# A recurrent scan on one core: keys of eight steps written at once, four buffers for beta and query, GpSimd's products ordered block by block

**Trace summary.** How to read it: one execution, slowest core, us unless ns; L and a number is a source line. 1 busy time by engine, 2 the same in 40 slices (tenths; PEclk the granted TensorE clock), 3 DMA queues, 4 the chain that set the end, 5 groups by cost and what they waited for, 6 DMA issues and landing times.

```text
span 797.5 us, 18008 instructions
## 1 busy us (share of the span) xinstructions
PE 651.3 (82%) x6171; PEld 544.9 (68%) x6171; DVE 603.9 (76%) x1002; ACT 411.6 (52%) x1038; POOL 517.3 (65%) x417
## 2 busy tenths in 40 slices
PE   7799999999999979458777787777888777970796
PEld 5477677666667657358777777777777777770796
DVE  3476667666766655989999999999999999640574
ACT  2476777767776734324444444444444444420554
POOL 1367777777777741647788888888888886007244
PEclk9899999999999999778999999999999999965899
DMA  4011111111111590000000000000000000222331
GB/s 165 21 36 34 33 33 33 27 33 33 33 33 33 108 141 2 0 0 1 1 1 0 0 0 0 0 0 0 0 0 0 0 0 0 106 106 99 96 91 49
DMA packets 27045, 26.90 MB, mean 34 GB/s; under 512 B 5152, under 2 KB 25120, under 8 KB 26640
## 3 DMA queue, kind: packets, MB, share of 16 engines
q1 hardware_dynamic: 25520, 22.99, 11.8%
q0 software_dynamic: 1504, 3.62, 1.3%
HBM read 18.44 MB, written 8.17 MB: 33 GB/s over the span
## 4 chain that ended last, share of the span: by engine, by line
PE 42%; DVE 35%; issue 13%; POOL 5%; DVEq 2%; DMA 1%; ACT 1%; POOLq 0%; SPq 0%; ACTq 0%
DVE P L1052 9%; DVE pair L1069 8%; DVE pair L1078 7%; PE bank L370 7%; PE bank L346 5%; PE bank L386 5%; PE pair L359 4%; PE bank L330 4%; PE bank L452 3%; DVE S L1059 2%; POOL sorted_dram L853 2%; PE bank L389 2%; PE bank L348 2%; DVE dlt L1064 2%; POOL A L773 1%
## 5 line engine op out<-in xcount | busy, mean ns | idle before, releaser
L452 PE MATMUL bank<-P,cst 128*128 128x128 f32 x1024 | 153.6, 298 | 82.7 <-DVE P L1052 82.7
L452 PEld LDWEIGHTS bank<-P,cst 128*128 128x128 f32 x1024 | 132.5, 202 | 94.4 <-DVE P L1052 94.4
L820 POOL TENSOR_TENSOR A<-S,now 128x1024 f32<-128x1024 f32 x64 | 122.3, 1912 | 72.4 <-DVE S L1059 47.9
L829 POOL TENSOR_TENSOR QP<-S,now 128x1024 f32<-128x1024 f32 x64 | 150.4, 2370 | 1.3 <-PE bank L466 0.8
L608 ACT ACTIVATE rowf<-pair,nmx 128x257 f32<-128x257 f32 x256 | 118.0, 474 | 24.7 <-DVE nmx L897 24.7
L897 DVE TENSOR_REDUCE nmx<-pair 128x2 f32<-128x514 f32 x128 | 82.7, 687 | 62.3 <-PE pair L359 62.2
L757 POOL TENSOR_TENSOR rowf<-rowf,rinv 128x1028 f32<-128x1028 f32 x64 | 121.6, 1900 | 6.3 <-DVE rinv L913 6.3
L466 PE MATMUL bank<-QP,cst 128*128 128x128 f32 x1024 | 120.2, 273 | 2.0 <-POOL QP L829 1.4
L661 ACT ACTIVATE pair<-pair 128x1024 f32<-128x1024 f32 x64 | 64.6, 1009 | 106.0 <-DVE pair L1078 103.0
L466 PEld LDWEIGHTS bank<-QP,cst 128*128 128x128 f32 x1024 | 117.3, 188 | 2.3 <-POOL QP L829 1.6
L1059 DVE SCALAR_TENSOR_TENSOR S<-pair,wown,SP 128x1024 f32<-128x1024 f32 x64 | 82.0, 1281 | 2.9 <-ACT pair L661 1.1
(11 more groups left out here) (170 smaller groups left out, 1078.6 us busy)
## 6 DMA issues: line engine op xcount, KB each, us to landing
ctxr<-in_ctxT_dram SPq DMA_DIRECT2D x64, 129.0 KB, 2.1
sorted_in<-sorted_dram SPq DMA_DIRECT2D x23, 129.0 KB, 2.0
sorted_dram<-cst SPq DMA_DIRECT2D x2, 1472.0 KB, 16.0
S<-in_w_dram SPq DMA_DIRECT2D x1, 2048.0 KB, 8.1
xcn<-in_w_dram SPq DMA_DIRECT2D x1, 2048.0 KB, 7.9
out_dram<-cst SPq DMA_DIRECT2D x1, 1472.0 KB, 15.7
cst<-in_cst_dram SPq DMA_DIRECT2D x1, 1343.0 KB, 8.2
x<-in_xT_dram SPq DMA_DIRECT2D x4, 256.0 KB, 4.9
```

The lines of the kernel that those rows point to most:

```text
L452: last = mm(part, C("minus"), P1[:, g, :, m:m + 4], start=(m == 0), stop=(m == N_ST - 4))
L820: pool.tensor_tensor(A[:, g, :, :], S[:, pos % 2, g, :, :], now[:, pos % 2, g, :].unsqueeze(2).to_broadcast([128, N_ST, N_ST]), ALU.mult). ...
L829: pool.tensor_tensor(QP[:, pos % 2, g, :, :], S[:, (pos + 1) % 2, g, :, :], now[:, pos % 2, 2:3, :].to_broadcast([128, N_ST, N_ST]), ALU.m ...
```

**Starting point.**

| What | Value |
|---|---|
| Median of three runs | 800.26 us (799.29 to 804.2) |
| The profiled execution: its own time | 799.57 us |
| The profiled execution: its span | 797.5 us |
| Busy: TensorE, VectorE, ScalarE, GpSimd | 651.3, 603.9, 411.6, 517.3 us |
| Scan: first and last start of L1052's line | 334.65 us, 662.01 us |
| VectorE busy from 380 to 500 us, from 500 to 600 us | 116.72 of 120 us, 98.30 of 100 us |
| One step in the middle (L1052, 526.30 to 536.55 us) | 10.25 us |
| One step at the opening (L1052, 347.06 to 359.08 us) | 12.02 us |
| Granted TensorE clock, 340 to 360 us and 500 to 600 us | 0.76 and 1.00 |

**Computes.**

```python
def step(S, inp):
    logits_t, k_t, v_t, beta_t, q_t = inp
    ...
    kn = k_t / (jnp.linalg.norm(k_t, axis=-1, keepdims=True) + 1e-06)
    retrieved = jnp.einsum('bnij,bnj->bni', S, kn)
    delta = v_t - retrieved
    outer = delta[..., :, None] * kn[..., None, :]
    S_upd = jnp.tanh(beta_t[..., None] * S + outer)
    w = uw[..., None, None]
    S_new = (1.0 - w) * S + w * S_upd
    Sq = jnp.einsum('bnij,bj->bni', S_new, q_t)
```

**Modification.** The keys of eight steps are written by two instructions of 128x256 (one per block) at the start of each group of eight steps, in place of one of 128x64 in every step. VectorE's loop body becomes eight steps, with the first eight in straight code. The tile `now` gets four buffers in place of two, so the copies wait for the query product of three steps earlier and not of one; ScalarE's and GpSimd's loop bodies become four steps. GpSimd's order in a step was A of block 0, A of block 1, QP of block 0, QP of block 1; it becomes A of block 0, QP of block 0, A of block 1, QP of block 1.

```diff
-        now = sb("now", [128, 2, 3, N_ST])
+        now = sb("now", [128, 4, 3, N_ST])
...
             def beta_query(t, pos):
-                if pos >= 2:
-                    act.wait_ge(qp_ok, 2 * t - 2)
+                if pos >= 4:
+                    act.wait_ge(qp_ok, 2 * t - 6)
...
-            def beta_state(t, pos):
+            def beta_state(t, pos, g):
                 pool.wait_ge(step_in, 2 * t + 2)
+                pool.wait_ge(st_ok, 2 * t + g + 1)
+                if pos >= 1:
+                    pool.wait_ge(arg_ok, 2 * t + g - 1)
+                pool.tensor_tensor(A[:, g, :, :], S[:, pos % 2, g, :, :],
+                                   now[:, pos % 4, g, :].unsqueeze(2).to_broadcast([128, N_ST, N_ST]),
+                                   ALU.mult).then_inc(bs_ok, 1)
+
+            def query_state(t, pos, g):
+                pool.wait_ge(st_ok, 2 * t + g + 3)
+                if pos >= 2 and g == 0:
+                    pool.wait_ge(sq_mm, t - 1)
+                pool.tensor_tensor(QP[:, pos % 2, g, :, :], S[:, (pos + 1) % 2, g, :, :],
...
+            def step(t, pos):
                 for g in range(G2):
...
+                    if pos < T - 1:
+                        beta_state(t + 1, pos + 1, g)
+                    query_state(t, pos, g)
...
-            def keys(t, pos):
-                v.tensor_tensor(bank[0][:, pos % 2 * 64:pos % 2 * 64 + 64].rearrange("p (g j) -> p g j", g=G2),
-                                rowf[:, bass.ds(t, 1), 0:64].rearrange("p o (g j) -> p (o g) j", g=G2),
-                                nrm3[:, bass.ds(G2 * t, G2)].unsqueeze(2).to_broadcast([128, G2, N_ST]),
-                                ALU.mult).then_inc(knp_ok, 1)
+            def keys(i):
+                for g in range(G2):
+                    v.tensor_tensor(bank[0][:, :].rearrange("p (t g j) -> p t g j", t=8, g=G2)[:, :, g, :],
+                                    rowf[:, bass.ds(8 * i, 8), g * N_ST:(g + 1) * N_ST],
+                                    nrm3[:, bass.ds(8 * G2 * i, 8 * G2)].rearrange("p (t g) -> p t g", g=G2)[:, :, g:g + 1]
+                                    .to_broadcast([128, 8, N_ST]), ALU.mult).then_inc(knp_ok, 1)
...
-            def step(t, pos):
-                state_keys(t, pos, 0)
+            def step(t, pos, i):
+                if pos % 8 == 0:
+                    keys(i)
+                state_keys(t, pos, 0, i)
                 if pos >= 1:
                     blend(t - 1, pos - 1, 1)
-                if pos < T - 1:
-                    keys(t + 1, pos + 1)
-                state_keys(t, pos, 1)
+                state_keys(t, pos, 1, i)
...
-            for t in range(4):
-                step(t, t)
-            with dve.Fori(2, T // 2 - 1) as i:
-                for u in range(2):
-                    step(2 * i + u, 4 + u)
-            for t in range(T - 2, T):
-                step(t, t)
+            for t in range(8):
+                step(t, t, 0)
+            with dve.Fori(1, T // 8) as i:
+                for u in range(8):
+                    step(8 * i + u, 8 + u, i)
```

More of the change, by code:

```diff
@@ L652, in beta_query @@
             def beta_query(t, pos):
-                if pos >= 2:
-                    act.wait_ge(qp_ok, 2 * t - 2)
-                nc.scalar.copy(now[:, pos % 2, 0:2, :], BT[:, bass.ds(t, 1), :, :].rearrange("p o g i -> p (o g) i")).then_inc(step_in, 1)
-                nc.scalar.copy(now[:, pos % 2, 2:3, :], rowf[:, bass.ds(t, 1), 192:224]).then_inc(step_in, 1)
+                if pos >= 4:
+                    act.wait_ge(qp_ok, 2 * t - 6)
+                nc.scalar.copy(now[:, pos % 4, 0:2, :], BT[:, bass.ds(t, 1), :, :].rearrange("p o g i -> p (o g) i")).then_inc(step_in, 1)
+                nc.scalar.copy(now[:, pos % 4, 2:3, :], rowf[:, bass.ds(t, 1), 192:224]).then_inc(step_in, 1)
             def tanh(t, g):
@@ L677, in _ @@
             beta_query(0, 0)
-            for t in range(2):
+            for t in range(4):
                 step(t, t)
-            with act.Fori(1, T // 2 - 1) as i:
-                for u in range(2):
-                    step(2 * i + u, 2 + u)
-            for t in range(T - 2, T):
+            with act.Fori(1, T // 4 - 1) as i:
+                for u in range(4):
+                    step(4 * i + u, 4 + u)
+            for t in range(T - 4, T):
                 step(t, t)
@@ L812, in _ @@
             pool.wait_ge(prep_ok, 1)
-            def beta_state(t, pos):
+            def beta_state(t, pos, g):
                 pool.wait_ge(step_in, 2 * t + 2)
-                for g in range(G2):
[L817 to L831, removed]
-            def step(t, pos):
-                if pos < T - 1:
-                    beta_state(t + 1, pos + 1)
-                query_state(t, pos)
@@ L838, in _ @@
-            beta_state(0, 0)
-            for t in range(2):
+                pool.wait_ge(st_ok, 2 * t + g + 1)
[9 more added lines that the diff above has]
+                pool.tensor_tensor(QP[:, pos % 2, g, :, :], S[:, (pos + 1) % 2, g, :, :],
+                                   now[:, pos % 4, 2:3, :].to_broadcast([128, N_ST, N_ST]),
+                                   ALU.mult).then_inc(qp_ok, 1)
@@ L840, in _ @@
+            def step(t, pos):
+                for g in range(G2):
+                    if pos < T - 1:
+                        beta_state(t + 1, pos + 1, g)
+                    query_state(t, pos, g)
+            for g in range(G2):
+                beta_state(0, 0, g)
+            for t in range(4):
                 step(t, t)
[L841 to L844, removed]
+            with pool.Fori(1, T // 4 - 1) as i:
+                for u in range(4):
+                    step(4 * i + u, 4 + u)
@@ L1037, in flat, with state_keys @@
                 return ap.rearrange("p i j -> p (i j)")
-            def keys(t, pos):
-                v.tensor_tensor(bank[0][:, pos % 2 * 64:pos % 2 * 64 + 64].rearrange("p (g j) -> p g j", g=G2),
-                                rowf[:, bass.ds(t, 1), 0:64].rearrange("p o (g j) -> p (o g) j", g=G2),
-                                nrm3[:, bass.ds(G2 * t, G2)].unsqueeze(2).to_broadcast([128, G2, N_ST]),
-                                ALU.mult).then_inc(knp_ok, 1)
+            def keys(i):
+                for g in range(G2):
+                    v.tensor_tensor(bank[0][:, :].rearrange("p (t g j) -> p t g j", t=8, g=G2)[:, :, g, :],
+                                    rowf[:, bass.ds(8 * i, 8), g * N_ST:(g + 1) * N_ST],
+                                    nrm3[:, bass.ds(8 * G2 * i, 8 * G2)].rearrange("p (t g) -> p t g", g=G2)[:, :, g:g + 1]
+                                    .to_broadcast([128, 8, N_ST]), ALU.mult).then_inc(knp_ok, 1)
             def key_rows(pos, g):
-                c = pos % 2 * 64 + g * N_ST
+                c = pos % 8 * 64 + g * N_ST
                 return bank[0][:, c:c + N_ST].unsqueeze(1).to_broadcast([128, N_ST, N_ST])
-            def state_keys(t, pos, g):
-                dve.wait_ge(knp_ok, t + 1)
+            def state_keys(t, pos, g, i):
+                dve.wait_ge(knp_ok, 2 * i + g + 1)
                 dve.wait_ge(st_ok, 2 * t + g + 1)
@@ L1093, in step @@
                 argument(t, 1)
-            keys(0, 0)
-            for t in range(4):
-                step(t, t)
-            with dve.Fori(2, T // 2 - 1) as i:
-                for u in range(2):
-                    step(2 * i + u, 4 + u)
-            for t in range(T - 2, T):
-                step(t, t)
+            for t in range(8):
[3 more added lines that the diff above has]
+                    step(8 * i + u, 8 + u, i)
             blend(T - 1, T - 1, 1)
```

**Effect.** The edit cost 2.5% of the run time.

The changed kernel takes 819.3 us, the median of six runs (817.56 to 824.15), beside 800.67 us for the kernel before on the same chips (six runs). The ratio is 1.025, with a 95% interval of 1.0214 to 1.0285: slower. The profiled execution has a span of 817.5 us; before it was 797.5 us.

The account below looks back on a forecast made before the run. VectorE's row of instructions was taken to bound the scan at 10.25 us a step; 0 to 2 us lost plus new keys of 2.6 less 0.2 us gave +2.4 to +4.4 us on 800.3: 803.0 us, range 798.5 to 806.5.

Parts of the forecast that it names:

- VectorE sets the pace, and only what lengthens its row counts: Scan: VectorE, busy 98.30 of 100 us, sets the 10.25 us step; only shortening or lengthening its row of instructions counts.
- Taking the key out of each step gains nothing, since it filled a wait for the blend: Each scan step: removing the key instruction gains 0 to -0.06 us, so 0 to 2 us are lost in 32 steps.
- A new key instruction takes 0.42 us, so the four pairs cost 2.6 us: Keys ahead of block 0's product: 256 columns take 0.42 us, 0.33 after overlap; eight are 2.6 us, less 0.2 us.
- the sum had been +2.4 to +4.4 us: Whole kernel: lost key fill, 0 to 2 us, plus new keys, 2.6 less 0.2 us, against 800.3 us.
- Neither the buffers nor GpSimd's new order is worth time: Scan: GpSimd's A of block 0 starts 0.7 us sooner, block 1's about 0.7 us later; neither is worth time.
- It comes out clearly slower if TensorE's clock stays down for more steps: Opening steps: TensorE's clock kept down five more steps, 8.9 us more, 812 us; slower by over 1%: 0.06.

**Why the prediction missed.**

The change cost 18.6 us. The main cause is that VectorE's new key instructions ("keys" below), which read two SBUF operands, are held until the GpSimd instruction beside them ends: 3.80 us for a pair that takes 0.76 us when GpSimd is idle, three times, and TensorE's clock falls while it waits for them. With GpSimd made to wait for the keys the kernel took 803.31 us and not 819.3; with one of the two operands moved to PSUM, and no wait changed, 805.39 us. The Trainium skill, "SBUF — State Buffer", section "Who interferes with whom", states this: a VectorE instruction with two SBUF inputs contends with a GpSimd instruction that reads SBUF, whoever starts first keeps the shared pair of ports for the whole instruction, and the other is blocked. The traces agree, to the ends of the instructions: in the changed kernel the two keys of the third group end 0.3 us behind GpSimd's two products, and in the version with an operand in PSUM both run inside one GpSimd product in 0.75 us.

**"VectorE sets the pace, and only what lengthens its row counts": right for an ordinary step, not for all.** An ordinary step stayed at 10.2 us. In the steps at a low clock TensorE set the pace: behind the third group's keys VectorE waited 1.85 us for TensorE's sums. Such steps hold 6.6 us of the loss.

**"Taking the key out of each step gains nothing, since it filled a wait for the blend": right in mechanism.** From the product of block 0 to that of block 1 it is 2.58 us without the key and 2.61 us with it. That is a gain of 0.03 us, and not a loss of up to 0.06, about 1 us in all. The 1.39 us from blend to product was that of the last step only: in the loop without keys it is 1.32 us, and the blend itself starts 0.03 us sooner.

**"A new key instruction takes 0.42 us, so the four pairs cost 2.6 us": the step that failed.** It took the duration of an operation by its columns, as if it ran alone, and put what GpSimd does beside it at nothing. The duration holds for the first pair, whose two keys both start before GpSimd's product (0.76 us, 0.67 us from the first key to the product). The three pairs in the loop stand where GpSimd is multiplying state by beta and then by the query, and cost 3.7 us each, 11.1 us in all; about 2 us of that are the keys' own time, as forecast, and about 9 us the hold. With the hold taken away, by GpSimd's wait or by the operand in PSUM, a step with keys is 0.66 us longer than others, and the kernel is 0.5% and 0.6% slower than before: by the medians +4.4 and +6.3 us, where the sum had been +2.4 to +4.4 us.

**"Neither the buffers nor GpSimd's new order is worth time": wrong as to the order.** The old key instruction, which reads two SBUF operands too (528.79 us in the trace of before), fell into the 1.05 us in which GpSimd was idle between its two products of state and beta:

```profile
525.99 1.91 POOL L820 TENSOR_TENSOR A<-S,now 128x1024 f32<-128x1024 f32 x1 [0.73 <-ACT now L656]
...
528.95 1.91 POOL L820 TENSOR_TENSOR A<-S,now 128x1024 f32<-128x1024 f32 x1 [1.05 <-DVE S L1059]
```

The new order puts the query product there. With four buffers, the new order and the old keys the kernel took 827.98 us (one run), 29 us more than before, and the key of 64 columns took 0.95 us (median) and not 0.22. With the new keys, two buffers and the old order it took 807.02 us, 8.1 us more than before: there only the first key of a pair is held, 2.23 us a pair. The keys of eight steps thus take away part of the harm that the new order does to the old keys (18.6 us are left of 29), and the new order makes the harm of the new keys greater. The buffers and the order weren't run apart; that the order is the one that costs is read from the timelines, where the query product does the holding.

**"It comes out clearly slower if TensorE's clock stays down for more steps": the effect was real, its place and its cause were others.** It was forecast for the opening, from longer straight code, and there no step more was slow than before. It came behind each pair of keys in the loop: at the third group, after 5.48 us without work for TensorE, the granted clock is 0.59 over the next 6.75 us (1.2 GHz for most of them, 2.4 GHz at the end), two matmuls take 0.80 us and not 0.49, and the step takes 12.04 us. The three steps behind keys lose 5.2 us. With 16 matmuls that nobody reads put into each gap the same step took 10.08 us at a clock of 1.00, while the keys were as slow as before, and the kernel took 807.07 us. The Trainium skill, "TensorE: Matmul & The Clock Gate", section "What's actually happening", says that an idle TensorE goes back to 1.2 GHz; the trace agrees, with the 0.59 behind the gap of 5.48 us.

Of the 20.0 us between the two profiled executions 11.1 us are the steps with keys, 5.2 us the clock behind them, 1.4 us one more slow step and 0.4 us the first pair of keys; about 1 us comes off in the ordinary steps, at 0.02 to 0.03 us each, and in the opening ones. The last 2.8 us lie before and behind the scan; their cause stays open.

The sign could be read in the trace of before. Of its 32 key instructions the shortest took 221 ns, the median 223 ns, and one 1216 ns:

```profile
L1040 DVE TENSOR_TENSOR bank<-rowf,nrm x32: 221/223/1216, 334.4 to 651.6; 128x64 f32 x26, 128x64 f32<-128x64 f32 x6
```

It is the one at 335.79 us, ready while GpSimd is in the first of its two opening products (335.00 to 338.78 us for both):

```profile
335.00 3.78 POOL L820 TENSOR_TENSOR A<-S,now 128x1024 f32<-128x1024 f32 x2 [5.13 <-ACT now L656]
335.79 1.22 DVE L1040 TENSOR_TENSOR bank<-rowf,nrm 128x64 f32<-128x64 f32 x1
...
336.92 1.21 DVE L1052 TENSOR_TENSOR P<-S,bank 128x1024 f32<-128x1024 f32 x1
```

Such a product takes 1.91 us, so the first ends at 336.91 us. The key ends at 337.01 us, and the next instruction starts at 336.92 us. Every other VectorE instruction of a step that combines two tensors reads one of them from PSUM, and the means of these four differ by at most 3 ns (1281, 1229, 1227 and 1213 ns before; 1281, 1230, 1227 and 1216 ns after).

**What to carry to other kernels.**

Before moving or batching a VectorE instruction, note where its inputs lie: with both in SBUF, it cost its own time here only in a gap of GpSimd, and otherwise up to the rest of the GpSimd instruction on top; and reordering GpSimd can close the gap in which such an instruction used to run. Moving one small operand to PSUM removed the hold here, with no wait and no order changed. A maximum far over the median of a group is worth one look at the timeline: here it pointed to the mechanism before the change was made.

**What the runs showed of the hardware.**

A pair of keys of 3.8 us cost nearly 5.5 us per group, as behind the gap that it left on TensorE (5.48 us) the sums ran at half the clock for the most part. After a gap of 1.77 to 2.43 us ahead of the same sums the first two matmuls took 0.49 us, though here and there the clock fell behind such a gap too, in the sums that begin at 482.85 us in the changed kernel for one. Keeping TensorE busy with matmuls that nobody reads bought back that part: the step behind took 10.08 us in place of 12.04. GpSimd pays as well, but little: its product between the two keys took 2.53 us, where 2.37 us is usual.
